# Two score strips kept in their rows on chip, maxima folded a chunk later, and four rooms for the last scores

## The diff under test

- Score groups of strips 31 and 30 are copied into eight rooms each that together are the row buffers `eB[0]` and `eB[1]`, so the row parts of both are not loaded again. They are still stored to `escr`, for the columns of others. The last 16 groups (strips 29 and 28) take four rooms in turn; before, eight served all 32 groups.
- `fold` 2 to 8 come one chunk of columns later and use banks 7 and 6 in turn; folds 8 and 9 and the first two `negm_rows` move into the first strip of the last stage.
- The row part of strip 30 is turned by four packs on TensorE (`P_PACK_IN`), inside the matmuls of strip 31, instead of by DMA.
- Residual rows of the first two strips are loaded by GpSimd's queue. The first score loads go to SyncE's queue, and the ternary weights (2048 KB) are loaded at the beginning of the last chunk.
- In the last stage VectorE takes the second layer norm's statistics by halves; the subtraction for the third strip stands right behind the first half of `out1`. At the end, `second(29)` and `second(30)` stand around the last pack, and the last store is cut in two.
- Not shown below: at the beginning, statistics of a few strips (`ln_stats`, `rstd`) stand somewhat earlier in VectorE's and ScalarE's programs, and the sum for the weights' scale is taken two groups later.

```diff
-SLOT += [(8, 9, 10, 11, 0, 1, 2, 3)[i % 8] for i in range(N_SC - N_EARLY)]
+SLOT += [12 + cc for cc in range(NCH)] + [20 + cc for cc in range(NCH)]
+SLOT += [i % 4 for i in range(2 * NCH)]
...
+P_PACK_IN = {(0, 20): 4, (0, 26): 5, (1, 0): 6, (1, 6): 7}
...
-        ering += [at(R_WT + i * 2 * KiB, 512, F32, f"er{8 + i}")
-                  for i in range(4)]
+        ering += [None] * 4
...
+        ering += [eB[k][:, i * 512:(i + 1) * 512]
+                  for k in range(2) for i in range(NCH)]
...
+        def load(eng, t):
+
+            I = ORD[t]
+            k = t % 3
+            n = (I + 1) * P
+            if t >= 3:
+                eng.wait_ge(a_row, t - 2)
+                if t >= 4:
+                    eng.wait_ge(a_col, t - 3)
+            upto = N_SC - 1
+            if t == 1:
+                upto = SIDX[(31, 7)]
+            elif t == 2:
+                eng.wait_ge(p_er, SIDX[(28, 3)] + 1)
+                upto = SIDX[(28, 0)]
+            elif t == 3:
+                upto = SIDX[(28, 0)]
+            if t <= 4:
+                for i in newest(upto):
+                    eng.wait_ge(d_er[SLOT[i]], er_no(i))
+            if t == 1:
+                eng.wait_ge(v_ap, NST)
+                for s in range(29, 32):
+                    eng.wait_ge(d_lt[s % 3], lt_no(s))
+            if t >= 2:
+                eng.dma_start(eB[k][:, 0:n],
+                              es_d[I * P:(I + 1) * P, 0:n]).then_inc(
+                                  d_row[k], 16)
+            if t >= 1:
+                eng.dma_start(
+                    eB[k][:, n:S].rearrange("p (j x) -> p j x", x=P),
+                    es_d[(I + 1) * P:S, I * P:(I + 1) * P].rearrange(
+                        "(j p) x -> p j x", p=P)).then_inc(d_col[k], 16)
...
+            eng.wait_ge(p_er, SIDX[(28, 6)] + 1)
+            for t in range(2):
+                I = ORD[t]
+                eng.dma_start(xres[t][:, :],
+                              x_d[I * P:(I + 1) * P, :]).then_inc(d_rs0[t], 16)
...
                 eng.reduce_max(rm3[:, a:b, 8],
-                               MC[:, 0:(b - a) * P].rearrange(
...
+            def copy_row(t):
+                eng.wait_ge(p_mr, t)
+                eng.tensor_copy(mrow[:, :], MB[:, 0:P]).then_inc(v_mc, 1)
...
-                eng.wait_ge(p_mr, t)
-                eng.tensor_copy(mrow[:, :], MB[:, 0:P]).then_inc(v_mc, 1)
...
-                if g == (29, 0):
+                if g == (28, 1):
                     fold(1, 30, 31)
                     spread_negm(1)
-                if I == 28 and cc >= 1:
-                    fold(cc + 1, 4 * cc - 4, 4 * cc)
-                if g == (28, 5):
-                    sub(1)
+                if I == 28 and cc >= 2:
+                    fold(cc, 4 * cc - 8, 4 * cc - 4)
+            fold(8, 24, 28)
             fold(9, 28, 30)
             spread_negm(2)
...
+                if t < 2:
+                    eng.wait_ge(d_rs0[t], 16)
+                else:
+                    eng.wait_ge(d_res[t % 2], pt_no(t))
...
+            def ln2_stats(t, nb):
+
...
-            for t in range(NST):
-                if t >= 1:
-                    out1_half(t - 1, 1)
-                    ln2_moments(t - 1)
-                if 1 <= t < NST - 2:
+            rl(0)
+            copy_row(1)
+            sub(1)
+            spread_negm(3)
+            copy_row(2)
+            out1_half(0, 0)
+            ln2_stats(0, 0)
+            sub(2)
+            for t in range(1, NST):
+                out1_half(t - 1, 1)
+                ln2_stats(t - 1, 1)
+                if t + 2 < NST:
+                    copy_row(t + 2)
                     sub(t + 2)
-                if t >= 1:
-                    ln2_apply(t - 1)
+                ln2_apply(t - 1)
                 rl(t)
                 out1_half(t, 0)
-                if t >= 2:
+                ln2_stats(t, 0)
+                if 2 <= t < LAST:
                     final(t - 2, 0)
                     final(t - 2, 1)
                 if t + 3 < NST:
                     spread_negm(t + 3)
-                if t == 0:
-                    sub(2)
             out1_half(LAST, 1)
-            ln2_moments(LAST)
+            ln2_stats(LAST, 1)
+            final(LAST - 2, 0)
             ln2_apply(LAST)
+            final(LAST - 2, 1)
             for t in (LAST - 1, LAST):
                 final(t, 0)
                 final(t, 1)
...
+                t = k // 4
                 eng.wait_ge(p_pk, k + 1)
                 if k == 0:
                     eng.wait_ge(p_er, SIDX[(28, 1)] + 1)
-                eng.copy(pT[0][:, k * D:(k + 1) * D],
-                         bank[4 + k % 2][:, :].bitcast(BF16)).then_inc(a_pk, 1)
+                elif k == 4:
+                    eng.wait_ge(p_er, SIDX[(28, 5)] + 1)
+                a = k % 4 * D
+                n = min(a + D, (ORD[t] + 1) * P) - a
+                eng.copy(pT[t][:, a:a + n],
+                         bank[4 + k % 2][:, :].bitcast(BF16)[:, 0:n]).then_inc(
+                             a_pk, 1)
...
+                if t < 2:
+                    eng.wait_ge(a_er, SIDX[(I, 7)] + 1)
+                    eng.wait_ge(v_diag, DIAG_NO[(I, 7)])
+                else:
+                    eng.wait_ge(d_row[t % 3], row_no(t))
...
-                elif t == 2:
-                    eng.wait_ge(p_pk, 4)
+                elif t < 4:
+                    eng.wait_ge(p_pk, 4 * t - 4)
...
-                        if g == (30, 2):
-                            load(0)
-                        if g == (28, 0):
-                            load(1)
                         if g == (28, 1):
                             exp_row(0)
-                        if g == (28, 3):
-                            load(2)
                         if g == (28, 5):
                             exp_row(1)
-                            load(3)
-                        if g == (28, 6):
-                            exp_col(1)
+            exp_col(1)
+            for k in range(4, 8):
+                p_pack_out(k)
...
-                if k == 1:
+                if k <= 2:
                     eng.wait_ge(a_te, TNO[("f", 31)])
                 else:
-                    eng.wait_ge(v_fold, k - 1)
+                    eng.wait_ge(v_fold, k - 2)
                 eng.wait_ge(v_cm, CM_NO[last])
+                bk = bank[6 + k % 2]
...
                 tb = bank[4 + k % 2][:, :].bitcast(BF16)
                 if k == 0:
                     eng.wait_ge(a_fT, len(PSEQ))
-                    eng.wait_ge(a_row, 1)
-                elif k >= 2:
+                if k % 4 == 0:
+                    eng.wait_ge(a_row, t + 1)
+                if k >= 2:
                     eng.wait_ge(a_pk, k - 1)
-                for j in range(NH):
+                a = k % 4 * NH
+                b = min(a + NH, ORD[t] + 1)
+                for j in range(a, b):
                     inst = eng.transpose(
-                        tb[:, j * P:(j + 1) * P],
...
                 if t == 1:
-                    eng.wait_ge(a_te, TNO[("f", 31)])
+                    eng.wait_ge(v_fold, 8)
...
-                        if g == (29, 0):
+                        if g == (28, 1):
                             fold(1, 30, 31, (30, 7))
-                        if g[0] == 28 and g[1] >= 1:
-                            fold(g[1] + 1, 4 * g[1] - 4, 4 * g[1],
-                                 (28, g[1] - 1))
-                        if g == (28, 2):
-                            negm_rows(1)
-            fold(9, 28, 30, (29, 7))
+                        if g[0] == 28 and g[1] >= 2:
+                            k = g[1]
+                            fold(k, 4 * k - 8, 4 * k - 4, (28, k - 2))
...
@@ -1107,14 +1151,24 @@
                     if nb == 0 and t >= 1:
                         eng.wait_ge(a_col, t)
                     for pos, j in enumerate(order):
-                        if (nb, pos) == (0, 6):
+                        if t == 0:
+                            if (nb, pos) == (0, 2):
+                                fold(8, 24, 28, (28, 6))
+                            if (nb, pos) == (0, 6):
+                                fold(9, 28, 30, (29, 7))
+                            if (nb, pos) == (0, 16):
+                                negm_rows(1)
+                            if (nb, pos) == (1, 4):
+                                negm_rows(2)
+                        elif (nb, pos) == (0, 6):
                             if t + 2 < NST:
                                 negm_rows(t + 2)
-                            if t >= 1:
-                                lsum(t)
+                            lsum(t)
+                        if t == 0 and (nb, pos) in P_PACK_IN:
+                            p_pack(P_PACK_IN[nb, pos])
                         if nb == 0 and j == 0:
-                            if t == 0:
-                                eng.wait_ge(a_pk, 4)
+                            if t < 2:
```

(138 more changed lines are left out.)

7 lines of the change are left out of this document (removed).

## The program it belongs to

```python
def reference(x, W, b, weight):              # x (8, 4096, 1024) float32
    h = layernorm(x)
    f = einsum('bsd,hd->bsh', h, W) + b      # one projection for query, key and value
    e = einsum('bih,bjh->bij', f, f) + clip(|i - j|, 0, 10) * 0.01
    x = x + softmax(e) @ f
    scale = max(mean(|weight|), 1e-5)
    wt = clip(round(weight / scale), -1, 1)  # ternary
    return x + layernorm(x) @ (wt * scale).T
```

## Baseline

| | |
|---|---|
| time, 3 runs | 983.23 us median, 982.23 to 992.05 |
| profiled execution: its own time, span of the slowest core (core 3) | 986.48 us, 984.9 us |
| spans of cores 0, 1, 2, 4, 5, 6, 7 | 965.1, 959.7, 966.4, 966.0, 967.0, 962.7, 961.0 us |
| busy on core 3: TensorE, VectorE, ScalarE, GpSimd | 934.4 us (95%), 569.8, 313.7, 281.7 us |
| matmuls of attention (L1120), scores (L966), second projection (L1034), first (L949) | 232.1 + 231.8, 233.8, 117.4, 113.7 us |
| TensorE between 480 and 900 us | 420.00 us busy of 420.00 |
| the same between 401 and 417 us | 0.43 us busy of 16.00 |
| eight transposes of a pack of `p`, in the chain | 0.45 us |
| reload of a strip's row, 1984 KB, issue to landing | 13.4 us (median) |

### Profiler output for the unedited kernel

The page is one execution under the profiler, slowest core; times in us unless marked ns, Lnnn a source line. Parts: engine busy times, 40 slices in busy tenths (PEclk is TensorE's granted clock), DMA queues, the critical chain, the costliest instruction groups (busy, mean ns, idle before and its releaser), DMA issues.

```text
span 984.9 us, 15162 instructions; the slowest of 8 cores (959.7 to 984.9 us)
## 1 busy us (share of the span) xinstructions
PE 934.4 (95%) x4668; PEld 452.7 (46%) x4668; DVE 569.8 (58%) x909; ACT 313.7 (32%) x481; POOL 281.7 (29%) x304
## 2 busy tenths in 40 slices
PE   7989998999999998379999999999999999999997
PEld 6754443444444444134444444444444444444443
DVE  6676675979784675083455355454655546455432
ACT  4645553343433443032222231321322223132200
POOL 5111120313131221043303323442533424344210
PEclk9999999999999998789999999999999999999999
DMA  9589997989977489986999899999998988988331
GB/s 275 180 226 213 257 265 212 272 230 249 192 208 151 141 289 266 124 238 177 243 215 229 227 220 213 235 234 223 223 236 210 237 224 226 230 211 192 102 82 64
DMA packets 250270, 207.83 MB, mean 211 GB/s; under 512 B 157648, under 2 KB 221520, under 8 KB 247888
## 3 DMA queue, kind: packets, MB, share of 16 engines
q1 hardware_dynamic: 170848, 105.15, 49.0%
q10 hardware_dynamic: 68592, 67.11, 26.2%
q0 software_dynamic: 10752, 34.61, 10.9%
HBM read 115.35 MB, written 53.48 MB: 171 GB/s over the span
## 4 chain that ended last, share of the span: by engine, by line
PE 85%; DMA 5%; DVE 3%; SPq 2%; issue 2%; ACT 1%; POOL 1%; DVEq 0%; ACTq 0%; POOLq 0%
PE pb L1120 42%; PE pb L966 21%; PE pb L1034 11%; PE pb L949 10%; DMA xres<-x 3%; SPq L1194 2%; DMA ln1T<-lnb 1%; DMA xb<-x 1%; POOL acc L370 1%; DVE st L403 1%; DVE st L404 0%; POOL acc L383 0%; DVE eB L509 0%; DVE lnb L422 0%; PE pb L927 0%
## 5 line engine op out<-in xcount | busy, mean ns | idle before, releaser
L1120 PE MATMUL pb<-f,pTb 128*128 128x512 bf16 x1024 | 231.8, 382 | 16.1 <-DMA pTb<-p 16.1
L966 PE MATMUL pb<-fT 128*128 128x512 bf16 (+3 forms) x1152 | 233.8, 363 | 1.0 <-ACT fT L725 1.0
L1120 PE MATMUL pb<-f,pTa 128*128 128x512 bf16 x1024 | 232.1, 383 | 0.0
L618 DVE SCALAR_TENSOR_TENSOR o<-pb,st,xres 128x512 f32<-128x512 f32 x64 | 48.1, 751 | 229.5 <-PE pb L1120 191.7
L966 PEld LDWEIGHTS pb<-fT 128*128 128x128 bf16 x1152 | 110.3, 98 | 117.7 <-issue 3.8
L1120 PEld LDWEIGHTS pb<-f,pTb 128*128 128x128 bf16 x1024 | 101.0, 100 | 135.4 <-issue 20.0
L349 POOL DMA_DIRECT2D escr<-er x144 | 78.0, 542 | 280.3 <-ACT er L743 196.5
L1120 PEld LDWEIGHTS pb<-f,pTa 128*128 128x128 bf16 x1024 | 101.2, 100 | 119.5 <-issue 4.4
L463 DVE TENSOR_REDUCE rm<-er 128x1 f32<-128x512 f32 (+2 forms) x144 | 92.0, 640 | 66.1 <-ACT er L743 61.3
L743 ACT COPY er<-pb 128x512 f32<-128x512 f32 (+2 forms) x144 | 78.1, 550 | 135.4 <-PE pb L966 108.8
L1034 PE MATMUL pb<-wqT,ln2T 128*128 128x512 bf16 x512 | 117.4, 383 | 1.4 <-ACT ln2T L703 1.4
(11 more groups left out here) (84 smaller groups left out, 501.2 us busy)
## 6 DMA issues: line engine op xcount, KB each, us to landing
escr<-er POOLq DMA_DIRECT2D x120, 256.0 KB, 6.1
xres<-x SPq DMA_DIRECT2D x32, 512.0 KB, 6.6
out<-outb SPq DMA_DIRECT2D x32, 512.0 KB, 5.6
xb<-x SPq DMA_DIRECT2D x27, 512.0 KB, 6.2
fst<-ft SPq DMA_DIRECT2D x16, 512.0 KB, 7.3
wst<-wt SPq DMA_DIRECT2D x8, 512.0 KB, 12.6
eB<-escr ACTq DMA_DIRECT2D x2, 1984.0 KB, 13.4
eB<-escr ACTq DMA_DIRECT2D x2, 1920.0 KB, 24.3
```

The costliest lines, as they stand in the source:

```text
L966: inst = eng.matmul(bk[:, 0:n].rearrange("p (a x) -> p a x", x=P), fT4[:, I, h, :], fT4[:, 4 * cc:4 * cc + n // P, h, :], start=(h == 0), ...
L1120: inst = eng.matmul(bank[2 * (t % 2) + nb][:, :], pT[t % 2][:, j * P:(j + 1) * P], f_sb[:, j * D + nb * 512:j * D + (nb + 1) * 512], start ...
```

## Timing with the edit

New time over old: 0.9644, so faster.

The kernel with the change takes 945.92 us (median; 942.54 to 947.85), the one before 982.73 us (975.97 to 992.05). The ratio is 0.9644, with a 95% interval of 0.9583 to 0.9704: faster by 3.6%, or 37 us. Some executions are a few per cent slower whatever the kernel; times here are medians of all executions and ratios use the fast ones alone, so a ratio can differ a little from the quotient of two times.

A forecast was written before the change was run, and what follows sets the result against it. TensorE, busy 95% of the span, was taken to bound the kernel. Gains less costs took core 3 from 985 by 26 to 959 us, with other cores ending near 958; with launch overhead the forecast was 958 us, range 948 to 970.

The forecast's parts named there:

- The sign: Whole kernel: faster, with a chance of 0.92, against 0.06 for within 1% and 0.02 for slower.
- the main cause: Core 3's wait for the p transpose of strip 30, 16.1 us, goes because TensorE packs that strip itself.
- the sum: Core 3's gains from waits, clock and half stores, less costs of packs and four rooms: 985 - 26 = 959 us.
- the sum began at the last score groups: The change acts between the last score groups and the third round of attention, above all on the slowest core.
- cannot fall much below: Other cores, longest 967.0 us, gain some 9 us from folds, clock and tail, ending near 958 us, limiting the slowest core.
- launch overhead: Added at the end to reach 958 us for the whole kernel, with no size given.
- Half of the lost clock was to return: Clock of 0.87 over 16 us and 0.76 over 17.4 us of matmuls lost 6 us; 3 us may return.
- Waits that the change answers: Core 3, whole span: transpose 16.1, maxima row 2.1, folds 5.3, last pack 1.5, together 25 us, gone.
- Core 3 as a whole: The slowest core's span falls by 26 us, from 985 to 959 us.
- Four rooms for the last scores: The last 16 score groups share four rooms instead of eight, which can cost 2 us.
- The worry that late stores hold the rounds back: Stores landing at 9.6 us hold each round of four score groups back by 3 us, 12 us in all.

## Review

### Why the prediction was wrong

Forecast were 958 us with a range of 948 to 970, a gain of 25 us. Measured were 945.92 against 982.73 us, a gain of 37 us (ratio 0.9644, interval 0.9583 to 0.9704). The sign and the main cause held; the gain in the sum was too small by 12 us, and the time lies 2 us outside the range.

**The main cause** of the gain is that strip 30's softmax row is no longer turned by a DMA transpose at the change of stages. Put alone into the kernel before, the four packs on TensorE brought 971.2 us against 994.9 us on the same chip, a ratio of 0.9792 (0.9711 to 0.9873), or 20 of the 37 us. Taken out of the kernel after, this part alone brought the time back to 992.2 us, with TensorE waiting 16.8 to 51.9 us for the transpose on all eight cores. The wait of 16.1 us on core 3, and a landing of 39.0 us after the issue, were what made that core 985 us long where the others had 960 to 967. Which core it hits changes: in 13 further executions of the kernel before, 31 of 104 core spans were over 975 us.

**The step that failed: the sum began at the last score groups.** It had no term for the beginning, where the change also moves the statistics of early strips and the sum for the ternary scale. With that order put back, the kernel took 956.6 us, 11 us more, and waits of 4.9 us for a strip's transpose and 2.8 us for the scale's sum were back. In the traces of before and after the last chunk's projection begins at 304.17 and 293.30 us on core 3. The trace of before had it in plain sight: TensorE's busy tenths in the first slices are 7989998, and these waits of its matmuls on core 3 all lie ahead of 304 us:

```profile
PE pb L927 <- DVE lnb L422: 5.5, 3, 2.8
...
PE pb L1081 <- DVE tmp L515: 2.8, 1, 2.8
...
PE pb L949 <- DMA ln1T<-lnb: 2.1, 1, 2.1
```

Of these the second and third are gone after, and 4.0 of the 5.5 us are left. Up to 310 us core 3 had 15.5 us without a matmul before and 7.3 after; for the remaining 3 us of its 11 the traces show only a lower clock, 0.99 from 100 to 310 us, which is an estimated 2 us. These 11 us are nearly as much as the whole error of 12.

**That the slowest core "cannot fall much below" 958 us, since the others would save some 9 us:** wrong for the same reason. Core 0, which had no stall, went from 965.1 to 939.2 us, 26 us: 10.0 in the beginning, 5.6 in the last chunk, 10.4 after it. The sum also names a launch overhead and adds nothing for it; in the profiled execution of before it is 986.48 - 984.9 = 1.6 us.

**Half of the lost clock was to return, 3 of 6 us:** mis-sized. On core 3 all of it returned: the granted clock is 1.00 (2.4 GHz) where it was 0.87 and 0.76. Two more stretches of core 3 had lost clock that the sum did not count, 0.94 over 20.3 us of matmuls from 360 to 385 us and 0.96 over 38.8 us from 437 to 480 us, together an estimated 2.8 us; both are 1.00 after. What went with it are the idle gaps ahead of these stretches, and two kernels show the tie. With the folds put back early, and their waits of 3.0 and 1.3 us with them, core 3 had 0.89 from 350 to 380 us against 1.00 in the kernel after. With the transpose put back, core 5 had 0.52, close to the level of 1.2 GHz, from 430 to 450 us, around the end of its stall of 49.8 us, and 1.00 from 450 to 470 us.

**Waits that the change answers, 25 us on core 3:** right within 2 us. The transpose's 16.1 and the maxima row's 2.1 us went to none, the folds' 5.3 to 0.9, the last pack's 1.5 to 0.9, and GpSimd's 2.5 to 1.1. Two more were left out of the sum and went too, 1.7 us for the spread maxima and 1.4 us for ScalarE's copy at the end. With the folds put back early the kernel took 950.3 us, 4.4 us more: the waits of 5.3 us return, and the 2.1 us for the copy of the last score group are not among the waits then.

**Core 3 as a whole:** the sum took 26 us off it, and the traces show 46.4. The beginning (10.9 us), the clock (3 us mis-sized, 2.8 us not counted) and the two waits left out (3.1 us) make 20 of that difference of 20; as the waits in the sum came out 2 us smaller than forecast, about 2 us stay without a cause.

**Four rooms for the last scores, 2 us:** the number looks right by luck. TensorE does wait 2.1 us for the copy of the last score group into its room, but on core 3 the room held that copy for only 0.7 us, and on no core did rooms hold the last copies for more than 1.0 us. The rest is ScalarE, which came to the last copies late, behind 3.6 us of exponentials for strip 30's row; before, 3.0 and 1.3 us of waits for the folds stood in that place. The worry that late stores hold the rounds back was right only beside other traffic: with two reloads of 2 MB put back, stores landed after 7.1 us in the median, a wait of 7.1 us stood ahead of the first attention matmul, and the time was 956.9 us. So beside four rooms it is worth 11 us not to load the rows again; what it is worth with eight rooms was not measured.

**The parts against the whole:** packs 20 us (added alone to the kernel before), the beginning 11 us and the folds 4 us (each undone alone) make 35 of the 37 us. This is no strict balance. The kernel after was not timed beside those two, and by ratios they come to 7 and 1 us; and the packs undone alone cost 46 us, more than the whole gain. The rows kept on chip are not in this sum; they are what lets four rooms do at a price of 1 us or less.

**Left open:** why the same transpose, put back into the new order, takes 34 to 73 us and stalls all cores, where before it took 15 to 39 us. It is not the queue that the column loads stand in: with those loads moved to ScalarE's queue the kernel still took 990.2 us.

### What to carry to other kernels

Before a sum is made for the place where a diff seems to act, go through the whole diff and the whole list of waits, and give each small reordering at the beginning its own term: here 11 of 37 us lay there. When one core of eight is long by a single wait on a DMA transpose, and TensorE can do the same in four packs of 0.45 us inside matmuls that run anyway, that wait is the first to take away. Count rooms by how late a store lands with the traffic that will be there: four held copies back by 1 us or less where the median was about 5 us, and TensorE waited 7 us where it was 7.1. And look behind a wait that matches a forecast: here only a third of the 2 us came from the rooms.

### What the runs showed of the hardware

A DMA transpose of 128 x 3968 bf16 (1.02 MB) landed after 15 to 39 us in the kernel before, and after 34 to 73 us in the two kernels that put it back; meanwhile the issuing queue stood still for up to 62 us. On the core with the longest hold the packets of its queue took 83.5% of the 16 DMA engines' time over 40 us for 0.68 MB. In the steady part of the last stage the same kind of transfer, up to 30 blocks, landed after 13.5 us at most on core 3 of the kernel after, and no one waited. The Trainium skill, "DMA: Bandwidth & Descriptors", section "Latency and other measured facts", gives 261 GB/s as the effective bandwidth of such a transpose in its slower layout; by that figure 1.02 MB would take an estimated 3.9 us. No landing of strip 30's row here was that short, so in this crowd the measurement decides.

TensorE's share of the same work is small: eight transposes of 128 x 128 bf16 take 0.45 us between matmuls, 56 ns each. The Trainium skill, "VectorE: DVE Perf Modes", section "The three transpose paths", has 390 ns for one on TensorE and 1309 ns for one by DMA. The order of the two agrees with the runs, where the quickest landing of strip 30's row by DMA, 14.9 us for 31 blocks, is 0.48 us a block; on TensorE, in a row of eight, one costs a seventh of the first figure.
